# Gated cross-attention block on eight cores: the mask through two 64-row array tiles, the tail of the attention by pairs of tiles, and the output projection in fp16 parts

## Chip, cores and metric

The kernel runs on the 8 cores of one Trainium2 chip. The cores do not talk to each other. The time is the device time of the slowest core, in microseconds (us); lower is better. The engines of a core are TensorE (PE; its weight loads are PEld), VectorE (DVE), ScalarE (ACT), GpSimd (POOL), and SyncE (SP), which here only issues DMAs.

## What is computed

```python
x = x + tanh(g_xattn) * attention(layernorm(x), ctx, ctx, W_q, W_k, W_v, W_o, q_pos, k_pos, mask)
x = x + tanh(g_ffn)   * product_key_ffn(layernorm(x), ...)

# attention: 16 heads of 8, for each of 128 batches of 64 tokens of 128 features
scores = Q K^T / sqrt(8) - slope_h * (q_pos - k_pos);  scores[mask == 0] = -inf
e      = exp(scores - max);   attn = e / (1 + sum(e));   out = (attn V) @ W_o.T
# ffn: a batch norm over ALL 8192 tokens, 2x8x32 key scores, top 8 of pairs, 8 experts for each token
```

The batch norm needs the statistics of the output of the attention over all tokens. So each core computes the attention of all 128 batches (with its own 16 batches first in the order), and then the feed-forward part for its own 16 batches alone.

## The kernel before

**Tiles and groups.** A tile is 128 partitions of tokens, that is 2 batches of 64. There are T = 64 tiles, and 4 of them are a group (NG = 16 groups). Q, K and V are projected by group: on ACT, `k_high`, `q_high`, `v_out`, `c_high` and `x_out` take projections out of PSUM or prepare their inputs; on POOL, `q_low`, `k_low` and `c_low` subtract the fp16 high part. Q and K go through DRAM (`q_d`, `k_d`), and SP reads them back in the layout that the scores need.

**The order.** Each engine runs a program written out by hand, and engines meet by semaphores. PE, DVE and ACT each have a function `step(k)` for k = 0 to T + 3, which interleaves different stages of several tiles. In step k PE does `scores(k)`, `values(k-2)`, `attn_wo(k-4)`, `probs_T(k-1)`, `attn_turn(k-3)`, and then one piece for the projections, by s = k mod 4: `project_q` (s = 0), `project_k` (1), `project_v` (2), or `z_turn` and `x_turn` (3). DVE does the row maximum (L1210), `shifted_scores(k)` (two halves, L1187), `residual(k-4)` (L1203), `attended(k-2)` (L1193, L1195, L1198), and statistics of rows for layer norms (`x2_stats`, `x_stats`); where s = 3 it also does `z_statistics`. ACT does its projection pieces, copies the transposed probabilities of tile k-1 out of PSUM (L760), does the exponentials of tile k (L765) and copies the turned attention of tile k-3 (`attn_out`, L721).

**Scores.** `scores(i)` first writes the mask term into the two PSUM banks 3 and 4 (8 heads each): a full-array bf16 matmul for each bank with the identity as weights and the mask term, broadcast over 8 heads, as moving operand (L900, 512 columns). On it 16 fp16 matmuls accumulate (L906), each of 64 rows of the array and 64 columns, with heads of bank 3 on rows 0 to 63 and heads of bank 4 on rows 64 to 127 in turn. The mask matmul for half n waits until DVE has read bank 3 + n of the tile before.

**Tail of the attention.** `values` multiplies probabilities and V into bank 7. `attended` adds 1 to the sums, takes the reciprocal and multiplies, `attn_turn` transposes the result (fp32) into bank 0, `attn_out` copies it to `aT`, `attn_wo` multiplies it with `WoT` in fp32 (a matmul in two records), and `residual` adds it to X, scaled by the gate.

**POOL.** In iteration g of its loop POOL does, in this order: `ln_variance(g+1)`, which waits for the statistics of the tiles of group g-2 (the last of them tile 4g-5) after the attention, `ln_root(g+1)`, `normalise_z(g-2)`, `q_low(g+2)`, half of `normalise_x(g+3)`, `k_low(g+2)`, the other half, `mask_term(g+1)` (L534, int32 mask to 0 or -1e30 in bf16, which the scores of group g+1 wait for), and `c_low(g+3)`.

Of the kernel before, what the change touches and what calls it, by code (L numbers as in the profile page):

```python
# [14 lines left out]
P = 128  # L15
# [10 lines left out]
XPIECE = 8  # L26
FH, NK, K8 = 8, 32, 8
HI, LO = 128, 8
PACK = 4
G4 = 4  # L30
# [24 lines left out]
CTX_W_SCALE = 2.0 ** 6  # L55
K_SCALE = QK_SCALE / (CTX_SCALE * CTX_W_SCALE)
# [51 lines left out]
def gated_block(nc, x, ctx_T, kpos, mask, g_x, g_f, wq_T, wk_T, wv_T, wo_T, gamma, beta, w_ffn, keys_T,  # L108
                key_in_T, key_out, slope_rows, out):
    x_t = x.rearrange("(i c) s d -> (c s) i d", c=2)  # L110
    mask_t = mask.rearrange("(i c) q k -> (c q) i k", c=2)
# [8 lines left out]
    with es:  # L120
# [61 lines left out]
        maskI = carve([P, T, S], I32)  # L182
# [3 lines left out]
        mb = [carve([P, G4, S], BF16) for _ in range(2)]  # L186
# [17 lines left out]
        den = carve([P, H])  # L204
        aT = carve([P, P])
# [13 lines left out]
        WvP = zcarve([P, 2, D], F16)  # L219

# [48 lines left out]
        attn_T, attn_T_sb, wo_ok, x2_ok = (sem(n) for n in ("attn_T", "attn_T_sb", "wo_ok", "x2_ok"))  # L269
# [29 lines left out]
        def wo_place(i):  # L299

            return PS[:, 7, 2 * P:3 * P] if i < T - 4 else PS[:, 4, 0:P]
# [34 lines left out]
        def _(sp):  # L336
# [4 lines left out]
            def load_mask(n):  # L341
                sp.dma_start(maskI[:, XPIECE * n:XPIECE * n + XPIECE, :],
                             mask_t[:, XPIECE * n:XPIECE * n + XPIECE, :]).then_inc(in_m[n], 16)
# [107 lines left out]
        def _(pool):  # L451
# [79 lines left out]
            def mask_term(g):  # L531
                wait(pool, in_m[G4 * g // XPIECE], 16)
                wait(pool, scores_ok, G4 * (g - 1))
                pool.tensor_scalar(mb[g % 2], maskI[:, G4 * g:G4 * g + G4, :], 0.0, MASKED, ALU.is_equal,  # L534
                                   ALU.mult).then_inc(mask_ok, 1)
# [135 lines left out]
        def _(act):  # L671
# [46 lines left out]
            def attn_out(i):  # L718
                wait(act, attn_T, i + 1)
                wait(act, wo_ok, i)  # L720
                act.activation(aT, PS[:, 0, 0:P], ACT.Copy).then_inc(attn_T_sb, 1)  # L721
# [15 lines left out]
            def step(k):  # L737
# [29 lines left out]
                if 3 <= k < T + 3:  # L767
                    attn_out(k - 3)
# [78 lines left out]
        def _(pe):  # L847
# [44 lines left out]
            def scores(i):  # L892
# [27 lines left out]
            def values(i):  # L920
# [3 lines left out]
                wait(pe, attn_ok, i)  # L924
                wait(pe, x2_ok, min(i - 2, T - 4))
                for p in range(HP):
                    for c in range(2):
                        last = pe.matmul(PS[64 * c:64 * c + 64, 7, 18 * p:18 * p + 18], ET[i % 2][:, p, 64 * c:64 * c + 64],  # L928
                                         Vt[g % VBUFS][:, t, c, p], start=True, stop=True)
                last.then_inc(av_ok, 1)  # L930

            def attn_turn(i):
                pe.wait_ge(attn_ok, i + 1)
                wait(pe, attn_T_sb, i)
                pe.transpose(PS[:, 0, 0:P], attn[:, i % 2].rearrange("p h d -> p (h d)"), idf).then_inc(attn_T, 1)

            def attn_wo(i):
                pe.wait_ge(attn_T_sb, i + 1)
                wait(pe, x2_ok, i)
                pe.matmul(wo_place(i), aT, WoT, start=True, stop=True).then_inc(wo_ok, 1)  # L940
# [24 lines left out]
            def step(k):  # L965
# [14 lines left out]
                if 3 <= k < T + 3:  # L980
                    attn_turn(k - 3)
# [112 lines left out]
        def _(dve):  # L1094
# [9 lines left out]
            def x2_stats(i):  # L1104
                dve.wait_ge(x2_ok, i + 1)
# [72 lines left out]
            first_normalise(2)  # L1178
            dve.wait_ge(gates_ok, 1)
# [273 lines left out]
```

## Time and profile before

| | |
|---|---|
| time, median of 3 runs | 447.43 us (446.29 to 448.96) |
| the profiled execution's own time | 446.03 us |
| its span, slowest core (7) | 443.9 us; the cores lie between 436.6 and 443.9 us |
| busy share of the span | PE 81%, PEld 65%, DVE 85%, ACT 59%, POOL 51% |
| mean granted TensorE clock, core 7 | 0.892 of full speed |
| attention steps | from 36.4 us (first row maximum) to about 303 us |
| feed-forward part | the rest, to the end |

Times in the rows are us from the start of the span, unless marked ns. A row of a timeline or of the chain merges like instructions that follow each other (x16 is sixteen). Instructions overlap: the next one often starts some 80 ns before the last one's end, so the cost of an instruction in a row of them is the distance from its start to the next start. A busy PE is not a PE at its peak, since matmuls are pipelined and their ends are modelled. A bracket such as [0.41 <-PE PS L906] tells for how long the engine was idle before the instruction, and what released it.

### The profile page before, as it was taken

The page shows a single profiled execution, that of the slowest core. Times are in us where ns is not written, and L with a number is a line of the kernel's source. Part 1 is how long each engine was busy: PE and PEld are TensorE (multiplying, and loading weights), DVE is VectorE, ACT ScalarE, POOL GpSimd, SP SyncE. Part 2 cuts the span into 40 slices and gives each one's busy share as a digit, 9 for nine tenths or more (in the row PEclk, how much of TensorE's full clock was granted, in tenths as well). Part 3 has the DMA queues.
Part 4 walks back from the last instruction along what each step waited for, and adds up shares of the span by engine and source line. Part 5 has one row for each costly group of instructions (what it writes and reads, how often), then busy time and mean ns, then how long its engine had stood idle before and what let it go on. Part 6 is the DMA issues. An engine that isn't in the chain of part 4 may idle for free.

```text
span 443.9 us, 15057 instructions; the slowest of 8 cores (436.6 to 443.9 us)
## 1 busy us (share of the span) xinstructions
PE 359.7 (81%) x5684; PEld 288.6 (65%) x5684; DVE 379.3 (85%) x1305; ACT 263.5 (59%) x561; POOL 225.7 (51%) x495
## 2 busy tenths in 40 slices
PE   0448999999999999999999998988695131749885
PEld 0224877887887787787788787778472031639885
DVE  5455888999999999999999899983499999999972
ACT  2154888989888888988988986560474111311110
POOL 5831657677688768768768734425113654100000
PEclk9995999999999999999999999996599555657669
DMA  6648643634643643644533424400000000000000
GB/s 159 128 102 187 194 129 93 172 121 107 158 120 86 180 128 102 158 128 101 140 105 95 124 81 124 154 3 1 1 1 1 1 1 1 1 4 3 13 15 25
DMA packets 61655, 38.24 MB, mean 86 GB/s; under 512 B 15632, under 2 KB 54544, under 8 KB 61584
## 3 DMA queue, kind: packets, MB, share of 16 engines
q1 hardware_dynamic: 61584, 37.28, 31.5%
q8 instruction: 46, 0.75, 0.7%
q14 instruction: 25, 0.20, 0.2%
HBM read 27.82 MB, written 9.18 MB: 83 GB/s over the span
## 4 chain that ended last, share of the span: by engine, by line
PE 39%; DVE 26%; ACT 17%; issue 11%; DMA 3%; POOL 2%; SPq 1%; ACTq 0%; DVEq 0%; POOLq 0%
PE PS L916 8%; PE PS L928 7%; ACT AR L765 5%; DVE A L1267 5%; PE PS L940 5%; ACT AR L708 4%; DVE AR L1337 4%; ACT AR L760 4%; PE PS L861 3%; PE PS L900 3%; PE PS L906 3%; DVE AR L1324 2%; PE PS L1075 2%; PE PS L869 2%; DVE AR L1187 2%
## 5 line engine op out<-in xcount | busy, mean ns | idle before, releaser
L760 ACT ACTIVATE AR<-PS 128x512 f32<-128x512 f32 x128 | 69.8, 596 | 42.8 <-PE PS L916 42.1
L1210 DVE TENSOR_REDUCE AR<-PS 128x16 f32<-128x1024 f32 x64 | 77.8, 1216 | 12.9 <-PE PS L906 12.8
L1187 DVE TENSOR_TENSOR AR<-PS,AR 128x512 f32<-128x512 f32 x128 | 82.5, 686 | 2.2
L928 PE MATMUL PS<-AR 128*64 128x18 f32 x2048 | 71.5, 212 | 6.1 <-DVE attn L1198 2.2
L765 ACT ACTIVATE AR<-AR 128x512 f32<-128x512 f32 x128 | 73.7, 632 | 0.0
L928 PEld LDWEIGHTS PS<-AR 128*64 128x64 f32 x2048 | 65.3, 138 | 10.3 <-ACT AR L760 6.2
L916 PE MATMUL PS<-idf,AR 128*128 128x128 f32 x512 | 67.4, 275 | 0.0
L916 PEld LDWEIGHTS PS<-idf,AR 128*128 128x128 f32 x512 | 58.6, 142 | 0.1
L508 POOL TENSOR_SCALAR AR<-X,ln_mean,ln_rstd 128x128 f32<-128x128 f32 x114 | 49.9, 449 | 1.7
L900 PE MATMUL PS<-AR,idb 128*128 128x512 bf16 x128 | 39.2, 387 | 3.7 <-DMA AR<-q_d 3.5
L906 PEld LDWEIGHTS PS<-AR 64*128 64x128 f16 x1024 | 22.2, 115 | 26.8 <-issue 26.8
L1267 DVE TENSOR_TENSOR A<-AR,iota 128x4096 f16<-128x4096 f16 x16 | 36.9, 2312 | 0.0
L838 ACT ACTIVATE AR<-PS 128x512 f16<-128x512 f32 x16 | 9.4, 596 | 41.2 <-PE PS L1056 41.2
L940 PE MATMUL PS<-AR 128*128 128x128 f32 x128 | 31.5, 328 | 2.3 <-DVE X L1203 0.7
L529 POOL TENSOR_TENSOR A<-AR,A 128x512 f16<-128x512 f32 x13 | 15.2, 1166 | 29.5 <-ACT AR L682 29.5
L906 PE MATMUL PS<-AR 64*128 64x64 f16 x1024 | 29.2, 198 | 0.0
L491 POOL TENSOR_TENSOR ln_pow<-ln_var,minus_half 128x8 f32<-128x8 f32 (+1 forms) x19 | 27.9, 1468 | 1.5
L1056 PEld LDWEIGHTS PS<-AR,A 64*128 64x128 f16 x1024 | 18.6, 114 | 14.4 <-DVE A L1267 12.4
L1025 PE MATMUL PS<-idh,planes 128*128 128x128 f16 x80 | 8.3, 299 | 24.2 <-POOL planes L635 13.3
L1056 PE MATMUL PS<-AR,A 64*128 64x16 f16 x1024 | 19.8, 176 | 9.9 <-DVE AR L1376 8.8
L869 PE MATMUL PS<-A 128*128 128x512 f16 x48 | 14.3, 411 | 14.7 <-DVE A L1159 11.7
L525 POOL TENSOR_TENSOR AR<-AR 128x512 f16<-128x512 f32 x14 | 16.4, 1168 | 18.5 <-ACT AR L688 18.3
(132 smaller groups left out, 755.6 us busy)
## 6 DMA issues: line engine op xcount, KB each, us to landing
AR<-k_d SPq DMA_DIRECT2D x96, 64.0 KB, 2.8
AR<-q_d SPq DMA_DIRECT2D x96, 64.0 KB, 3.2
X<-in_x SPq DMA_DIRECT2D x8, 512.0 KB, 6.7
AR<-in_ctx_T SPq DMA_DIRECT2D x16, 256.0 KB, 5.0
k_d<-AR SPq DMA_DIRECT2D x16, 256.0 KB, 2.2
q_d<-AR SPq DMA_DIRECT2D x16, 256.0 KB, 2.2
AR<-in_mask SPq DMA_DIRECT2D x8, 256.0 KB, 3.6
AR<-kpos_d SPq DMA_DIRECT2D x16, 128.0 KB, 3.4
```

The lines of the kernel that those rows point to most:

```text
L508: pool.tensor_scalar(dst[:, t, :], X[:, G4 * g + t, :], ln_mean[:, n % 2, i:i + 1], ln_rstd[:, n % 2, i:i + 1], ALU.add, ALU.mult).then_in ...
L760: act.activation(e_sb[:, 512 * n:512 * n + 512], PS[:, 5 + n, :], ACT.Copy).then_inc(e_T_sb, 1)
L765: act.activation(e[:, 512 * n:512 * n + 512], e[:, 512 * n:512 * n + 512], ACT.Exp, scale=1.0 / SCORE).then_inc(probs, 1)
L900: pe.matmul(PS[:, 3 + n, :].rearrange("p (h k) -> p h k", k=S), idb, mb[par][:, t].unsqueeze(1).broadcast_to([P, HG, S]), start=True, stop ...
L906: last = pe.matmul(PS[:, 3 + n, S * h:S * h + S], Qp[par][r, h].rearrange("p c s t -> p (c s) t")[:, :, t], Kp[par][r, h, t], start=False, ...
L916: last = pe.transpose(PS[:, 5 + n, c * P:c * P + P], E[i % 2][:, 2 * p:2 * p + 2, :].rearrange("p h k -> p (h k)"), idf)
L928: last = pe.matmul(PS[64 * c:64 * c + 64, 7, 18 * p:18 * p + 18], ET[i % 2][:, p, 64 * c:64 * c + 64], Vt[g % VBUFS][:, t, c, p], start=Tr ...
L940: pe.matmul(wo_place(i), aT, WoT, start=True, stop=True).then_inc(wo_ok, 1)
L1056: last = pe.matmul(PS[:, 2 * (n % RING) + a, 2 * LO * t:2 * LO * t + 2 * LO], A[r, n % A_SLOTS, u, :, k], Bm[p % 2].rearrange("p u c l k - ...
L1187: dve.tensor_tensor(E[i % 2][:, hs, :], PS[:, 3 + n, :].rearrange("p (h k) -> p h k", k=S), rows(smax[:, hs], S), ALU.subtract).then_inc(s ...
L1210: dve.tensor_reduce(smax, PS[:, 3:5, :].rearrange("p b (h k) -> p (b h) k", k=S), AX.X, ALU.max).then_inc(max_ok, 1)
L1267: dve.tensor_tensor(A[:, n % A_SLOTS], of_unit(hi16[:, p], gi).unsqueeze(2).broadcast_to(shape), iota.unsqueeze(1).broadcast_to(shape), AL ...
```

## The change

The mask term is stored the other way round: the host hands in the mask transposed (keys by queries) and twice over the 128 partitions, `mask_T`, so that a tile has 128 instead of 64 values in each partition. In `scores` the mask term is now the weights (64 rows by 128 columns) and a 64x64 identity, broadcast over 8 heads, is the moving operand: half n uses rows 64n to 64n + 63. The int32 mask sits in 3 slots of 8 tiles instead of whole, and its loads wait for a slot.

The tail of the attention works on pairs of tiles. The even and the odd tile share a bank for values, turned attention and projection, and pairs alternate between banks 7 and 0. `attended`, `attn_turn`, `attn_out`, `attn_wo` and `residual` are done once for each pair. The projection becomes three fp16 products for each tile (high by high, high by low, low by high); for it `attn_out` writes the high part with 128x256 elements, a new DVE operation `attn_low` computes the low part, and `WoP` holds the parts of the weights.

The order in a step changes too. PE does `attn_wo` in odd steps k and `attn_turn` (now ahead of `probs_T`) in even ones. DVE does `attn_low`, `attended` and `residual` in odd steps, with `attn_low` between the row maximum and `shifted_scores`; the statistics of two tiles (`x2_stats` of tiles k-6 and k-5, and `x_stats`) are in even steps. ACT does `attn_out` in even steps.

```diff
-        maskI = carve([P, T, S], I32)
+        maskI = carve([P, MASK_SLOTS, XPIECE, P], I32)
-        mb = [carve([P, G4, S], BF16) for _ in range(2)]
+        mb = [carve([P, G4, P], BF16) for _ in range(2)]
...
+        def tail_bank(pr):
+            return (7, 0)[pr % 2]
+        def wo_place(pr):
+            return PS[:, tail_bank(pr), 2 * P:4 * P]
...
             def load_mask(n):
+                wait(sp, mask_ok, XPIECE // G4 * (n - MASK_SLOTS + 1))
+                sp.dma_start(maskI[:, n % MASK_SLOTS], mask_T[:, XPIECE * n:XPIECE * n + XPIECE, :]).then_inc(in_m[n], 16)
...
+            def attn_out(pr):
+                wait(act, attn_T, pr + 1)
+                wait(act, wo_ok, pr)
+                act.activation(aP[:, 0], PS[:, tail_bank(pr), 0:2 * P], ACT.Copy, scale=ATTN_SCALE).then_inc(attn_hi, 1)
...
                 for n in range(NR):
+                    r = slice(64 * n, 64 * n + 64)
                     wait(pe, shifted, 2 * (i - 1) + n + 1)
-                    pe.matmul(PS[:, 3 + n, :].rearrange("p (h k) -> p h k", k=S), idb,
-                              mb[par][:, t].unsqueeze(1).broadcast_to([P, HG, S]), start=True, stop=False, skip_group_check=True)
+                    pe.matmul(PS[:, 3 + n, :].rearrange("p (h k) -> p h k", k=S), mb[par][r, t],
+                              idb[r, r].unsqueeze(1).broadcast_to([64, HG, S]), start=True, stop=False, skip_group_check=True)
...
+            def attn_turn(pr):
+                pe.wait_ge(attn_ok, pr + 1)
+                for j in range(2):
+                    last = pe.transpose(PS[:, tail_bank(pr), P * j:P * j + P], attn[:, j].rearrange("p h d -> p (h d)"), idf)
+                last.then_inc(attn_T, 1)
+            def attn_wo(pr):
+                if pr == 0:
+                    pe.wait_ge(wkv_ok, 3)
+                pe.wait_ge(attn_lo, pr + 1)
+                for j in range(2):
+                    for of_a, of_w in PRODUCTS:
+                        last = pe.matmul(wo_place(pr)[:, P * j:P * j + P], aP[:, of_a, P * j:P * j + P], WoP[:, of_w],
+                                         start=(of_a, of_w) == PRODUCTS[0], stop=(of_a, of_w) == PRODUCTS[-1])
+                last.then_inc(wo_ok, 1)
...
-                if 4 <= k:
-                    attn_wo(k - 4)
+                if 5 <= k and k % 2 == 1:
+                    attn_wo((k - 5) // 2)
+                if 4 <= k < T + 3 and k % 2 == 0:
+                    attn_turn(k // 2 - 2)
                 if 1 <= k < T + 1:
                     probs_T(k - 1)
-                if 3 <= k < T + 3:
-                    attn_turn(k - 3)
...
+            weight_parts(WoP, WoT)
...
+            def attended(pr):
+                dve.wait_ge(av_ok, 2 * pr + 2)
+                o = PS[:, tail_bank(pr), 0:2 * (HD + 1) * H].rearrange("p (t h e) -> p t h e", t=2, e=HD + 1)
+                dve.tensor_scalar(den, o[:, :, :, HD], 1.0, None, ALU.add).then_inc(den_ok, 1)
+                dve.wait_ge(den_ok, 2 * pr + 1)
+                dve.reciprocal(den, den).then_inc(den_ok, 1)
+                dve.wait_ge(den_ok, 2 * pr + 2)
+                wait(dve, attn_T, pr)
+                dve.tensor_tensor(attn, o[:, :, :, 0:HD], rows(den, HD), ALU.mult).then_inc(attn_ok, 1)
+            def attn_low(pr):
+                dve.wait_ge(attn_hi, pr + 1)
+                dve.scalar_tensor_tensor(aP[:, 1], PS[:, tail_bank(pr), 0:2 * P], ATTN_SCALE, aP[:, 0], ALU.mult,
+                                         ALU.subtract).then_inc(attn_lo, 1)
...
+                if k % 2 == 1 and 5 <= k:
+                    attn_low(k // 2 - 2)
                 if k < T:
                     shifted_scores(k)
...
+                if k % 2 == 1 and 3 <= k < T + 2:
+                    attended(k // 2 - 1)
+                if k % 2 == 1 and 5 <= k:
+                    residual(k // 2 - 2)
                 if s == 0:
                     wait(dve, var_ok, min(g + 1, NG + 1))
-                if 4 <= k:
-                    x2_stats(k - 4)
+                if k % 2 == 0 and 6 <= k < T:
+                    for i in (k - 6, k - 5):
+                        x2_stats(i)
```

## Rows read from the trace of the kernel before

**Rows 1.** Busy time by stretch: PE, PEld, DVE, ACT, POOL, then clock, DMA share, GB/s

```profile
140.00:180.00 40.00, 39.68 (x661) 32.21 (x659) 38.13 (x94) 34.19 (x76) 31.09 (x64) 1.00 0.45 127
...
265.94:292.46 26.52, 23.80 (x422) 19.60 (x418) 25.24 (x59) 15.18 (x34) 10.50 (x31) 1.00 0.40 118
```

**Rows 2.** The chain that ended last: start, length, what

```profile
153.79 0.86 PE PS L861 x2
...
156.93 0.87 PE PS L916 x8
...
157.91 0.65 PE PS L869 x3
...
194.59 0.68 PE PS L878 x12
```

**Rows 3.** Timeline of PE: start, length, line, output and input, count

```profile
34.73 1.01 PE L900 MATMUL PS<-AR,idb 128*128 128x512 bf16 x2 [3.54 <-DMA AR<-q_d]
...
155.01 0.45 PE L906 MATMUL PS<-AR 64*128 64x64 f16 x16
155.39 1.11 PE L928 MATMUL PS<-AR 128*64 128x18 f32 x32
156.44 0.49 PE L940 MATMUL PS<-AR 128*128 128x128 f32 x2
156.76 1.04 PE L916 MATMUL PS<-idf,AR 128*128 128x128 f32 x8
...
158.39 0.59 PE L900 MATMUL PS<-AR,idb 128*128 128x512 bf16 x2
158.92 0.45 PE L906 MATMUL PS<-AR 64*128 64x64 f16 x16
```

**Rows 4.** Timeline of DVE, steps 0 and 1 of a group and the next group's start

```profile
151.22 1.21 DVE L1210 TENSOR_REDUCE AR<-PS 128x16 f32<-128x1024 f32 x1
...
155.51 1.22 DVE L1210 TENSOR_REDUCE AR<-PS 128x16 f32<-128x1024 f32 x1 [0.41 <-PE PS L906]
156.76 1.29 DVE L1187 TENSOR_TENSOR AR<-PS,AR 128x512 f32<-128x512 f32 x2
157.97 0.34 DVE L1203 SCALAR_TENSOR_TENSOR X<-PS,gates,X 128x128 f32<-128x128 f32 x1
158.23 0.17 DVE L1193 TENSOR_SCALAR AR<-PS 128x16 f32<-128x16 f32 x1
...
158.92 0.29 DVE L1108 BATCH_NORM_STATS2 ln_in<-X 128x6 f32<-128x128 f32 x1
159.12 0.28 DVE L1102 BATCH_NORM_STATS2 ln_in<-X 128x6 f32<-128x128 f32 x1
...
167.02 0.68 DVE L1144 BATCH_NORM_STATS2 z_stats<-PS 128x6 f32<-128x512 f32 x1
167.61 1.21 DVE L1210 TENSOR_REDUCE AR<-PS 128x16 f32<-128x1024 f32 x1
```

**Rows 5.** Groups of DVE instructions with 256 elements: busy us, mean ns, idle before

```profile
L1382 DVE SCALAR_TENSOR_TENSOR AR<-PS,gates,X 128x256 f32<-128x256 f32 x4 | 1.9, 481 | 4.0 <-PE PS L1075 4.0
L1138 DVE SCALAR_TENSOR_TENSOR AR<-PS,AR 128x256 f16<-128x256 f32 x4 | 1.5, 419 | 1.6 <-ACT AR L686 1.6
```

**Rows 6.** Timeline of POOL in the same group

```profile
151.14 0.21 POOL L474 TENSOR_TENSOR ln_mean<-ln_in 128x8 f32<-128x8 f32 x1
...
160.81 1.18 POOL L525 TENSOR_TENSOR AR<-AR 128x512 f16<-128x512 f32 x1 [1.35 <-ACT AR L688]
...
162.93 1.10 POOL L534 TENSOR_SCALAR AR<-AR 128x256 bf16<-128x256 int32 x1
166.41 1.16 POOL L529 TENSOR_TENSOR A<-AR,A 128x512 f16<-128x512 f32 x1 [2.38 <-ACT AR L682]
```

**Rows 7.** Timelines of ACT and of the queue of SP in the same group

```profile
163.53 1.62 ACT L708 ACTIVATE AR<-PS 64x256 f32<-64x256 f32 x4
```

```profile
154.51 4.71 SPq L381 DMA_DIRECT2D AR<-q_d  x6
```

More of the change, by code:

```diff
@@ L26 @@
 XPIECE = 8
+MASK_SLOTS = 3
 FH, NK, K8 = 8, 32, 8
@@ L268, in gated_block @@
         e_T, e_T_sb, av_ok, den_ok, attn_ok = (sem(n) for n in ("e_T", "e_T_sb", "av_ok", "den_ok", "attn_ok"))
-        attn_T, attn_T_sb, wo_ok, x2_ok = (sem(n) for n in ("attn_T", "attn_T_sb", "wo_ok", "x2_ok"))
+        attn_T, attn_hi, attn_lo, wo_ok, x2_ok = (sem(n) for n in ("attn_T", "attn_hi", "attn_lo", "wo_ok", "x2_ok"))
         z_T, z_sb, z_stat, bn_ok = (sem(n) for n in ("z_T", "z_sb", "z_stat", "bn_ok"))
@@ L766, in step @@
                                        scale=1.0 / SCORE).then_inc(probs, 1)
-                if 3 <= k < T + 3:
-                    attn_out(k - 3)
+                if 4 <= k < T + 3 and k % 2 == 0:
+                    attn_out(k // 2 - 2)
             for k in range(T + 4):
@@ L923, in values @@
                 pe.wait_ge(v_sb, g + 1)
-                wait(pe, attn_ok, i)
-                wait(pe, x2_ok, min(i - 2, T - 4))
+                if i % 2 == 0:
+                    wait(pe, x2_ok, i // 2 - 1)
+                at = (HD + 1) * H * (i % 2)
                 for p in range(HP):
                     for c in range(2):
-                        last = pe.matmul(PS[64 * c:64 * c + 64, 7, 18 * p:18 * p + 18], ET[i % 2][:, p, 64 * c:64 * c + 64],
-                                         Vt[g % VBUFS][:, t, c, p], start=True, stop=True)
+                        last = pe.matmul(PS[64 * c:64 * c + 64, tail_bank(i // 2), at + 18 * p:at + 18 * p + 18],
+                                         ET[i % 2][:, p, 64 * c:64 * c + 64], Vt[g % VBUFS][:, t, c, p], start=True, stop=True)
                 last.then_inc(av_ok, 1)
[L932 to L940, printed above, removed]
+            def attn_turn(pr):
[12 more added lines that the diff above has]
+                last.then_inc(wo_ok, 1)
             def ffn_keys():
@@ L1188, in shifted_scores, with residual @@
                                       rows(smax[:, hs], S), ALU.subtract).then_inc(shifted, 1)
[L1190 to L1203 removed]
+            def attended(pr):
[3 more added lines that the diff above has]
+                dve.wait_ge(den_ok, 2 * pr + 1)
+                dve.reciprocal(den, den).then_inc(den_ok, 1)
+                dve.wait_ge(den_ok, 2 * pr + 2)
[5 more added lines that the diff above has]
+                                         ALU.subtract).then_inc(attn_lo, 1)
+            def residual(pr):
+                dve.wait_ge(wo_ok, pr + 1)
+                xi = X[:, 2 * pr:2 * pr + 2, :]
+                dve.scalar_tensor_tensor(xi, wo_place(pr).rearrange("p (t d) -> p t d", t=2), gates[:, 2:3], xi, ALU.mult,
                                          ALU.add).then_inc(x2_ok, 1)
@@ L1215, in step @@
                     c_low(2)
-                if 4 <= k < T:
-                    residual(k - 4)
-                if 2 <= k < T + 2:
-                    attended(k - 2)
-                if k >= T:
-                    residual(k - 4)
+                if k % 2 == 1 and 3 <= k < T + 2:
+                    attended(k // 2 - 1)
+                if k % 2 == 1 and 5 <= k:
+                    residual(k // 2 - 2)
                 if s == 0:
                     wait(dve, var_ok, min(g + 1, NG + 1))
-                if 4 <= k:
-                    x2_stats(k - 4)
-                for i in ((k,), (k,), (k, k + 1), ())[s]:
-                    if i + 2 * XPIECE < T:
+                if k % 2 == 0 and 6 <= k < T:
+                    for i in (k - 6, k - 5):
+                        x2_stats(i)
+                if k == T + 1:
+                    for i in range(T - 6, T - 2):
+                        x2_stats(i)
+                if k == T + 3:
+                    for i in range(T - 2, T):
+                        x2_stats(i)
+                if k % 2 == 0 and k + 2 * XPIECE < T:
+                    for i in (k, k + 1):
                         x_stats(i + 2 * XPIECE)
@@ L1423, in laid_out @@
         "kpos": kpos.reshape(T, 2, S).transpose(1, 0, 2).reshape(B, S),
-        "mask": mask,
+        "mask_T": np.tile(mask.reshape(T, 2, S, S).transpose(3, 0, 1, 2).reshape(S, T, P), (2, 1, 1)),
         "g_xattn": inputs["g_xattn"],
```

37 lines of the change are left out of this document (10 added, 27 removed).

## Prediction

> **What bounds the kernel now.** I read busy time by stretch first. In the attention, PE is busy for 39.7 of 40 us and DVE for 38.1, at the full granted clock [rows 1]: two engines are nearly full, so what counts is the loop between them. The timelines give the period: the row maximum of a group's first tile starts at 151.22 and the next group's at 167.61, so a group of four tiles takes 16.39 us [rows 4]. The chain of waits runs mostly through PE.
>
> PE's work in a group, start to start: values 1.05 (155.39 to 156.44), the fp32 projection 0.32, eight transposes 0.87 with 0.11 for the ninth, mask 0.53 (158.39 to 158.92), scores 0.38 [rows 2, 3]. That is 3.26 for a tile. The pieces by group are 0.86 (project_q), 0.65, 0.68 and, at 0.11 a transpose, 0.88 for z_turn and x_turn [rows 2]: 3.07. The sum is 16.1 of 16.39.
>
> DVE's work, start to start: maximum 1.25, both shifts 1.21, residual 0.26, attended 0.69, each statistic 0.20, z_statistics 0.59 [rows 4]. In a group: 4 x 3.41 + 8 x 0.20 + 0.59 = 15.8. DVE is idle for 0.5 us in a group, 0.41 of it ahead of the maximum at 155.51.
>
> The last two groups have no projections. From the maximum of tile 56 (265.94) to that of tile 63 (292.46) DVE is busy for 25.2 of 26.5 us [rows 1]; its sum is 7 x 3.61 + 0.59 = 25.9. There DVE is the bound.
>
> **The mask matmuls.** Before: two of 512 columns one after the other, 0.53 with the change to the 64-row tiles of the scores behind them; at 2.4 GHz 512 columns are 0.213, so 0.43 is streaming and 0.10 the change of shape. After: the two stand on different rows and banks. No row shows a 512-column pair in that form. The nearest is the scores: 16 matmuls of 64 columns would need 0.427 us one after another at 2.4 GHz, yet with the fill behind the last one in it the whole run shows 0.45, and the next kind starts 0.38 after the first [rows 3]. So the two row tiles run side by side. I take 0.10 + 0.22 = 0.32 for the pair, a gain of 0.21 a tile; the other bound is 0.53, no gain.
>
> The Trainium skill (TensorEngine Tiling (Array Packing), Key Properties) says that a change of tiling mode drains the array, and that different tiles run in parallel. The 0.10 agrees with the first. The rule speaks against mixing shapes; here the change of shape only moves from behind the mask to ahead of it, three in a tile as before, so by the rule too the sum stays.
>
> **PE in an odd step.** I call R the start of the row maximum. Values start at R - 0.12 and end at R + 0.93 [rows 3, 4]. Now attn_wo waits for attn_low, and this stands on DVE behind the maximum: the maximum holds DVE for 1.14 (1.22 less the usual overlap of 0.08), attn_low has the form of L1138, 0.42 [rows 5], and a hand-over costs about 0.05. So attn_wo starts at R + 1.62, and PE stands still for 0.69. Queued behind it are probs_T, which ACT's copies wait for, and the projection piece. This wait is new. attn_wo is 6 matmuls of the form of L878 (12 in 0.68): 0.34, with 0.05 for the return to fp32, against 2 x 0.32 for a pair before. probs_T ends at R + 2.88. With project_k (s = 1) 3.53, mask 0.32, scores 0.38, and 0.12 to the next R: 4.35. With z_turn and x_turn (s = 3): 4.58.
>
> DVE in an odd step: 1.14, attn_low 0.34, shifts 1.21, attended 0.69 + 0.17 for twice the elements = 0.86, residual 0.40 (form of L1382, 0.48 less 0.08 [rows 5]): 3.95, with z_statistics 4.54. So PE sets s = 1, and s = 3 is a tie.
>
> **An even step.** PE: values to R + 0.93, two transposes 0.22, probs_T 0.87 (2.02), then project_q 0.86 or project_v 0.68, mask, scores, 0.12: 3.70 (s = 0) and 3.52 (s = 2). DVE: 1.25 + 1.21 + four statistics 0.80 = 3.26, covered.
>
> PE's loop is 3.70 + 4.35 + 3.52 + 4.58 = 16.15, 0.24 under now: the gains, 0.84 for the mask and 0.5 for the projection, go into two waits of 0.69; the rest comes from stalls behind ACT. DVE's own sum is 2 x 3.95 + 2 x 3.26 + 0.59 = 15.0.
>
> **POOL's loop.** mask_term handles 512 instead of 256 elements. At 256 it takes 1.10; a small operation takes 0.21 [rows 6], so 0.9 grows with the elements: I take 2.0 (bounds 1.1, nothing grows, and 2.2, all does). Until now it ended at 164.03, and the next mask matmul comes 0.9 ahead of 167.61: 2.7 us of cover. But ln_variance starts POOL's round, and the statistics that it waits for move from step 4g-1 to the end of step 4g: R + 1.25 + 1.21 + 0.20 + 0.28 = R + 2.94, where POOL began at 151.14, R - 0.08, so far. From there to the mask term is 162.93 - 151.14 - 1.35 (a wait for ACT that goes) = 10.44. So mask_ok comes at R + 2.94 + 0.10 + 10.44 + 2.0 + 0.10 = 15.58, and mask 0.22 (the array is idle, no change of shape to pay; 0.05 for the start), scores 0.38 and 0.12 give a period of 16.35. That is above PE's 16.15: a late mask_ok is next. The likeliest period is 16.35, against 16.39; over about 13 groups -0.5 us.
>
> Covered: c_low waits for ACT for 2.38 [rows 6]. The operand loads of the next group end at 154.51 + 4.71 and some 3 us for landing, about 162.4, 4 us ahead of need [rows 7]; q_low and k_low come about 2 us later and push q_to_dram, k_to_dram and these loads on SP by as much, which fits. The mask loads double in bytes in longer runs; a load is due half a round of POOL or more later, and its slot wait is for a term two groups back, done by then. ACT's longest step (s = 3) has v_out and c_high, 163.53 to about 166.4 [rows 6, 7], 2.85 us; attn_out left it for even steps, as one operation of 256 elements, and its copies for values end about when PE needs them. The parts of Wo (two DVE operations) lie in the wait for the first scores.
>
> **The ends.** Tiles 0 and 1 run at half clock: their mask pair takes 1.01 us at 34.73, on the path after the wait for q_d [rows 3]; side by side it saves 0.4 each: -0.8. In the last seven steps, without x_stats, an even step is bound by the second shift: 2.46 + 0.08 + 0.05, mask 0.22, scores 0.38, 0.12: 3.31. Odd ones are 3.95 on DVE. 4 x 3.31 + 3 x 3.95 + 0.59 = 25.7; with the 0.65 that 26.52 holds beyond DVE's sum, 26.3: -0.2. The last pair has attn_low and wider operations in its chain, but the second half of its old chain, tile 63 behind tile 62, merges: +0.1.
>
> **Sum.** -0.5 - 0.8 - 0.2 + 0.1 = -1.4 us. The profiled execution took 446.03 (span 443.9), 1.4 under the median of 447.43; on the median it gives 446.0.
>
> **Rivals.** A measurement of this kernel can tell about 0.5% (2.2 us) from no change.
> 1. *As forecast*, the wait for attn_low and late mask_ok eat the gain, period 16.25 to 16.5: 444 to 448. Chance 0.50.
> 2. *mask_ok is early enough* (term under 1.8 us, or POOL's round shorter when ACT is never late): PE's loop of 16.15 or a little less binds, -0.24 to -0.35 x 13 - 0.8 - 0.2: 441.5 to 443.5. For it: POOL's prices are one row each. Chance 0.20.
> 3. *Evacuation is the bound*: the wait for attn_low costs nothing and DVE's 15.0 sets the pace, -1.35 x 13 - 1: about 429. Against it: 1.05 of values cannot cover 1.14 + 0.42. The Trainium skill (the same page, PSUM Bottleneck) says that after tiling the copies out of PSUM may become the bottleneck; DVE's 38.1 of 40 us points that way, my loop does not. Chance 0.06.
> 4. *Slower: the two mask matmuls do not overlap*, because for 512 columns the second waits for the first or its weights load late. Then PE's loop is 16.15 + 0.84 = 17.0: +0.6 x 13 and no gain at the start: about 455. It decides from a pair slot of about 0.40 on, where the loop passes 16.39 with the ends counted. Against it: the scores. Chance 0.12.
> 5. *POOL is slower than its rows*: wider mask term at 2.2 and more, or DVE and ACT lateness added to its round: period 16.55 to 16.8, 448.5 to 452. Chance 0.12.
>
> Range: 442 to 452 leaves out 3, 4 and a part of 2. Faster by over 0.5% (under 445.2): rivals 2, 3 and a sixth of 1, 0.34. Slower (over 449.7): 4, most of 5 and a little of 1, 0.23. Within: 0.43.
>
> **What would show it.** In the profile after: PE idle of about 0.7 us behind values in each odd step, released by attn_low; L900's two matmuls starting together, and the scores 0.22 behind them; L534 at 2.0 us; PE waiting for L534 once in a group; group period 16.35; DVE's busy share down. The prediction is wrong if PE does not wait for attn_low, if the second mask matmul starts 0.2 behind the first, or if POOL's round starts other than 3 us into the group.

## The result: 1.7% slower, and the profile after

The changed kernel took 456.22 us (median of five runs, 452.31 to 459.34), the kernel before 447.92 (446.29 to 449.66) beside it on the same chip: a ratio of 1.017 with a 95% interval of 1.0133 to 1.0208, +7.6 us. Forecast were 446.0 and a range of 442 to 452: wrong in sign, and out of the range. The profiled execution took 452.31, with a span of 450.2 on core 7. Times here are medians of all executions, while the ratios leave out those in the slower state that every kernel falls into at times.

**The attention** came out nearly as worked out. By stretch (span; busy PE, PEld, DVE, ACT, POOL; clock, DMA share, GB/s), the stretch that the first of [rows 1] shows of before:

```profile
140.00:180.00 40.00, 36.64 (x673) 30.51 (x672) 37.00 (x78) 33.93 (x70) 32.20 (x61) 1.00 0.51 134
```

PE's busy time fell from 39.68 to 36.64 and DVE's from 38.13 to 37.00 of 40 us; both now stand still part of the time. Where, the timelines of the two show (core 7, as all rows without another core), in steps 0 and 1 of the group that starts at 151.60; DVE first, against [rows 4]:

```profile
151.60 1.21 DVE L1232 TENSOR_REDUCE AR<-PS 128x16 f32<-128x1024 f32 x1
...
155.43 1.23 DVE L1232 TENSOR_REDUCE AR<-PS 128x16 f32<-128x1024 f32 x1 [0.53 <-PE PS L914]
156.57 0.41 DVE L1219 SCALAR_TENSOR_TENSOR AR<-PS,AR 128x256 f16<-128x256 f32 x1
156.90 1.28 DVE L1204 TENSOR_TENSOR AR<-PS,AR 128x512 f32<-128x512 f32 x2
...
158.31 0.35 DVE L1212 RECIPROCAL AR<-AR 128x32 f32<-128x32 f32 x1
...
159.70 1.22 DVE L1232 TENSOR_REDUCE AR<-PS 128x16 f32<-128x1024 f32 x1 [0.18 <-PE PS L914]
...
163.31 1.22 DVE L1232 TENSOR_REDUCE AR<-PS 128x16 f32<-128x1024 f32 x1 [0.29 <-PE PS L914]
...
167.92 1.21 DVE L1232 TENSOR_REDUCE AR<-PS 128x16 f32<-128x1024 f32 x1
```

PE in the same steps, against [rows 3]:

```profile
155.32 1.11 PE L937 MATMUL PS<-AR 128*64 128x18 f32 x32
157.04 0.51 PE L953 MATMUL PS<-A,AR 128*128 128x128 f16 x6 [0.61 <-DVE AR L1219]
157.39 1.04 PE L924 MATMUL PS<-idf,AR 128*128 128x128 f32 x8
158.27 0.81 PE L876 MATMUL PS<-A 128*128 128x512 f16 x3
159.01 0.39 PE L908 MATMUL PS<-idb,AR 64*128 64x512 bf16 x2
159.24 0.42 PE L914 MATMUL PS<-AR 64*128 64x64 f16 x16
...
166.58 0.60 PE L863 MATMUL PS<-idf,AR 128*128 128x128 f32 x4
167.12 0.39 PE L908 MATMUL PS<-idb,AR 64*128 64x512 bf16 x2
```

The mask pair (L908) takes 0.23 from its start to that of the scores, 0.53 before: the two row tiles run side by side. PE waits 0.61 for attn_low (L1219) behind values (L937). In the last step, 163.31 to 167.92, DVE has no idle time. The group takes 167.92 - 151.60 = 16.32 us; this time of a group is called the period below. Its mean over ten groups (tiles 8 to 48) is 16.38, and 16.45 before. Those ten hold a slower first one (16.87 and 16.97); from tile 32 to tile 48 the period is 16.33 after and 16.38 before. POOL, against [rows 6]:

```profile
154.66 0.21 POOL L480 TENSOR_TENSOR ln_mean<-ln_in 128x8 f32<-128x8 f32 x1 [2.73 <-DVE ln_in L1123]
...
165.05 1.95 POOL L541 TENSOR_SCALAR AR<-AR 128x512 bf16<-128x512 int32 x1
```

Its round starts 3.06 into the group and its mask term ends at 167.00, 0.12 ahead of the mask matmul at 167.12. That gap is no slack: it is 0.11 to 0.13 in each of the ten groups from 100 to 250 us, and it is 0.10 where PE demonstrably stands idle for the term (experiment 5, fp32 pairs). No idle time of PE shows here only because x_turn (L863) ahead of it ends at the same moment. So POOL's loop is on the path. The view of the waits between 60 and 250 us (total, times, longest):

```profile
ACT AR L767 <- PE PS L924: 24.6, 33, 1.7
POOL ln_mean L480 <- DVE ln_in L1123: 24.6, 11, 2.8
...
PE PS L953 <- DVE AR L1219: 14.1, 23, 0.6
```

**The end of the attention** holds the loss. The timelines of POOL show its round for z_turn(14), from the first instruction to the normalised rows. Before:

```profile
296.29 0.20 POOL L474 TENSOR_TENSOR ln_mean<-ln_in 128x4 f32<-128x4 f32 x1 [10.05 <-DVE ln_in L1108]
...
300.21 1.74 POOL L508 TENSOR_SCALAR AR<-X,ln_mean,ln_rstd 128x128 f32<-128x128 f32 x4
```

After:

```profile
302.63 0.21 POOL L480 TENSOR_TENSOR ln_mean<-ln_in 128x4 f32<-128x4 f32 x1 [12.58 <-DVE ln_in L1123]
...
306.54 1.74 POOL L514 TENSOR_SCALAR AR<-X,ln_mean,ln_rstd 128x128 f32<-128x128 f32 x4
```

PE in the same stretch, before first (z_turn is L889 and L896, ffn_keys L948 and L963):

```profile
302.75 0.73 PE L940 MATMUL PS<-AR 128*128 128x128 f32 x2 [0.43 <-ACT AR L721]
303.27 1.06 PE L889 MATMUL PS<-idf,AR 128*128 128x128 f32 x4
304.12 6.88 PE L948 MATMUL PS<-A 128*128 128x32 f32 x32
310.81 1.09 PE L889 MATMUL PS<-idf,AR 128*128 128x128 f32 x4
```

After:

```profile
303.24 0.82 PE L953 MATMUL PS<-A,AR 128*128 128x128 f16 x6 [1.06 <-DVE AR L1219]
308.43 1.09 PE L896 MATMUL PS<-idf,AR 128*128 128x128 f32 x4 [4.37 <-POOL AR L514]
309.31 6.87 PE L963 MATMUL PS<-A 128*128 128x32 f32 x32
316.00 1.09 PE L896 MATMUL PS<-idf,AR 128*128 128x128 f32 x4
```

In the two kernels the last projection starts within 0.5 us of the same moment. Then PE waits 4.37 us for POOL, and everything queued behind is late by 5.2: z_turn(14), the 32 matmuls of ffn_keys, which need nothing of that round, z_turn(15), and the batch statistics over both, which open the rest of the kernel. DVE's row of them, before:

```profile
312.67 0.59 DVE L1240 BATCH_NORM_AGGREGATE bn<-z_stats 128x2 f32<-128x96 f32 x1
```

After:

```profile
317.86 0.59 DVE L1269 BATCH_NORM_AGGREGATE bn<-z_stats 128x2 f32<-128x96 f32 x1
```

Below, "the tail" is the time from the maximum of tile 63 to the aggregation. It is 26.0 us on all eight cores after. Before it is 20.1 to 20.6 on cores 3 to 7, and 18.4 on cores 0 to 2.

**Why POOL starts late.** In the kernel before, x2_stats(59), the last of group 14, is in step 63. The diff handles the statistics by pairs in even steps under `6 <= k < T`, so its last call is in step 62, for tiles 56 and 57. Those of tiles 58 to 61 all stand in step 65, behind attended(31) and residual(30). Step 64 is in no branch. The prediction used this very rule for POOL's loop, but only for groups in mid-flow.

### The profile page after: what moved, and what is told of

Its sections match the earlier page's. It is cut to its first block, busy times and chain, and to the rows that moved or that the text cites. A ratio compares the mean times of both kernels' runs of the same rounds, so it can differ in the third digit from the quotient of the medians.

```text
span 450.2 us, 14810 instructions; the slowest of 8 cores (446.6 to 450.2 us)
## 1 busy us (share of the span) xinstructions
PE 342.7 (76%) x5748; PEld 279.1 (62%) x5748; DVE 372.1 (83%) x1212; ACT 261.5 (58%) x529; POOL 240.3 (53%) x495
## 4 chain that ended last, share of the span: by engine, by line
PE 35%; DVE 30%; ACT 16%; issue 11%; DMA 3%; POOL 3%; SPq 0%; ACTq 0%; DVEq 0%; POOLq 0%
PE PS L937 8%; PE PS L924 7%; ACT AR L767 6%; DVE A L1296 5%; ACT AR L715 4%; DVE AR L1366 4%; PE PS L868 3%; DMA X<-in_x 3%; DVE AR L1232 3%; ACT AR L772 3%; PE PS L944 2%; DVE AR L1353 2%; PE PS L1090 2%; PE PS L876 2%; PE PS L908 2%
## 5 line engine op out<-in xcount | busy, mean ns | idle before, releaser
L937 PE MATMUL PS<-AR 128*64 128x18 f32 x2048 | 71.3, 212 | 6.8 <-DVE X L1225 2.5
L937 PEld LDWEIGHTS PS<-AR 128*64 128x64 f32 x2048 | 65.4, 138 | 11.4 <-ACT AR L767 8.6
L924 PEld LDWEIGHTS PS<-idf,AR 128*128 128x128 f32 x512 | 57.1, 142 | 0.2
L480 POOL TENSOR_TENSOR ln_mean<-ln_in 128x8 f32<-128x8 f32 (+1 forms) x19 | 4.1, 215 | 61.7 <-DVE ln_in L1123 54.0
L914 PEld LDWEIGHTS PS<-AR 64*128 64x128 f16 x1024 | 28.0, 113 | 6.6 <-issue 0.5
L541 POOL TENSOR_SCALAR AR<-AR 128x512 bf16<-128x512 int32 x16 | 31.2, 1953 | 1.4
L953 PE MATMUL PS<-A,AR 128*128 128x128 f16 x192 | 16.6, 224 | 20.0 <-DVE AR L1219 20.0
L908 PE MATMUL PS<-idb,AR 64*128 64x512 bf16 x128 | 26.9, 393 | 4.9 <-DMA AR<-q_d 4.0
L497 POOL TENSOR_TENSOR ln_pow<-ln_var,minus_half 128x8 f32<-128x8 f32 (+1 forms) x19 | 27.9, 1467 | 1.5
L715 ACT ACTIVATE AR<-PS 64x256 f32<-64x256 f32 x64 | 25.3, 396 | 0.6
```

The lines of the kernel that those rows point to most:

```text
L715: last = act.activation(Vt[g % VBUFS][64 * h2:64 * h2 + 64, :, c, :, (HD + 1) * h2:(HD + 1) * h2 + HD], src[:, :, :, h2, :], ACT.Copy, sca ...
L914: last = pe.matmul(PS[:, 3 + n, S * h:S * h + S], Qp[par][r, h].rearrange("p c s t -> p (c s) t")[:, :, t], Kp[par][r, h, t], start=False, ...
L924: last = pe.transpose(PS[:, 5 + n, c * P:c * P + P], E[i % 2][:, 2 * p:2 * p + 2, :].rearrange("p h k -> p (h k)"), idf)
L937: last = pe.matmul(PS[64 * c:64 * c + 64, tail_bank(i // 2), at + 18 * p:at + 18 * p + 18], ET[i % 2][:, p, 64 * c:64 * c + 64], Vt[g % VB ...
```

## The experiments

All ratios are against the kernel before, with 95% intervals. The names T and g are those of the code. Periods are means over the ten groups from tile 8 to tile 48, as above, unless called steady. The steady period, from tile 32 to tile 48, agrees within 0.02 us on seven or eight of the cores, but for the fp32 pairs:

| kernel | steady period, us |
|---|---|
| before | 16.38 |
| changed; experiments 1 and 3; attn_wo late; statistics in odd steps | 16.33 |
| fp32 pairs | 16.22 to 16.27 |
| fp32 pairs, statistics in odd steps | 16.12 |
| the same, c_high late | 15.88 |
| mask part alone | 16.11 |
| mask part alone, c_high late | 15.77 |

**1. Group 14's statistics at step 64.** One pair moved in the changed kernel, nothing else:

```diff
-                if k % 2 == 0 and 6 <= k < T:
+                if k % 2 == 0 and 6 <= k <= T:
                     for i in (k - 6, k - 5):
                         x2_stats(i)
                 if k == T + 1:
-                    for i in range(T - 6, T - 2):
+                    for i in range(T - 4, T - 2):
                         x2_stats(i)
```

> The changed kernel, with the layer-norm statistics of tiles 58 and 59 taken in step 64 instead of step 65 (behind the other two of their four). Theory A (the loss is the late start of GpSimd's last rounds, 302.63 against 296.29 us, for which TensorE waits 4.4 us ahead of its last transposes): GpSimd starts its round behind step 64's statistics, about 5.5 us earlier, the time falls by 5 to 7 us, to 0.5% below or level with the kernel before (ratio 0.995 to 1.002). Theory B (the loss lies in the longer chain of the last pair, attn_low and the wider operations): the statistics are taken earlier but the end moves by less than 1.5 us, ratio 1.013 or more. Theory C (the loss is a lower TensorE clock in the feed-forward part): no change, 1.017.

Measured: 448.87 us, 1.0014 (0.9984 to 1.0044). The tail is 20.2 to 21.3 us instead of 26.0, while the period stays at 16.38. On core 7 PE no longer waits ahead of z_turn(14):

```profile
302.29 0.82 PE L953 MATMUL PS<-A,AR 128*128 128x128 f16 x6 [0.93 <-DVE AR L1219]
302.91 1.06 PE L896 MATMUL PS<-idf,AR 128*128 128x128 f32 x4
303.76 6.87 PE L963 MATMUL PS<-A 128*128 128x32 f32 x32
```

One pair of 0.2 us instructions, one step earlier, gives the loss back.

**2. The same lateness alone, put into the kernel before:**

```diff
-                if 4 <= k:
+                if 4 <= k < T - 2 or k >= T + 2:
                     x2_stats(k - 4)
+                if k == T + 1:
+                    for i in range(T - 6, T - 2):
+                        x2_stats(i)
```

> The kernel before, with one thing of the change: the statistics of tiles 58 to 61 are taken in step 65 instead of steps 62 to 65. Theory A: the last rounds of GpSimd start 4 to 6 us later, and the time grows by 5 to 7 us (ratio 1.011 to 1.016), although mask, pairs and products are as before. Theories B and C: within 0.3% of the kernel before.

Measured: 455.71 us, 1.0149 (1.0102 to 1.0196); tail 25.0 on every core, steady period 16.38 as before, and the same wait ahead of z_turn(14):

```profile
301.96 1.08 PE L889 MATMUL PS<-idf,AR 128*128 128x128 f32 x4 [4.71 <-POOL AR L508]
```

So neither the pairs nor the mask nor the fp16 products are needed for the loss.

**3. The late round stays, ffn_keys goes ahead of it** (changed kernel; TensorE's queue only):

```diff
+                if k == T + 3:
+                    ffn_keys()
                 if s == 3 and g >= 2:
                     wait(pe, v_sb, min(NG, g + 3))
...
                 step(k)
-            ffn_keys()
             z_turn(NG - 1, 2)
```

> The changed kernel as it is, but for the order of TensorE's queue in its very last step: the 32 matmuls of ffn_keys stand ahead of z_turn(14) instead of behind it. Nothing else moves, the statistics still come two steps late. Theory A (the loss is at the end: GpSimd's round for z_turn(14) starts 6.3 us later, and ffn_keys, which needs nothing of it, is queued behind the transposes that wait 4.37 us for it): ffn_keys now fills that wait. It starts near 303.7 us instead of 309.5 on core 7 and ends near 310.4; z_turn(14) follows, and z_turn(15) waits only for GpSimd's last round, whose end stays at 313.1, instead of 316.0: bn_aggr near 315.0 instead of 317.86, some 2.9 us less on every core, and the stretch from the maximum of tile 63 to bn_aggr 23.1 instead of 26.0. Ratio near 1.010 to 1.011 where the changed kernel has 1.017; what remains against the kernel before is the lateness of the last GpSimd round itself. Rival B (the loss is in the attention, or in the clock behind it): ffn_keys' place changes nothing, 1.016 to 1.018.

Measured: 451.41 us, 1.0094 (1.0058 to 1.0129); tail 23.0 to 23.2 on every core. On core 7:

```profile
299.00 0.82 PE L953 MATMUL PS<-A,AR 128*128 128x128 f16 x6 [1.06 <-DVE AR L1220]
299.62 6.98 PE L963 MATMUL PS<-A 128*128 128x32 f32 x32
306.41 1.09 PE L896 MATMUL PS<-idf,AR 128*128 128x128 f32 x4
308.95 1.11 PE L896 MATMUL PS<-idf,AR 128*128 128x128 f32 x4 [1.45 <-POOL AR L514]
```

The wait of 4.37 is filled, and a wait of 1.45 for POOL's last round is left: 2.8 us less, as theory A said. So on core 7 about half of the 5.8 us comes from what is queued behind the wait on PE; the other half stays.

**4. The mask part alone** on the kernel before (the new layout of the mask, the two row tiles, the wider term; attention untouched):

```diff
+                    r = slice(64 * n, 64 * n + 64)
                     wait(pe, shifted, 2 * (i - 1) + n + 1)
-                    pe.matmul(PS[:, 3 + n, :].rearrange("p (h k) -> p h k", k=S), idb,
-                              mb[par][:, t].unsqueeze(1).broadcast_to([P, HG, S]), start=True, stop=False, skip_group_check=True)
+                    pe.matmul(PS[:, 3 + n, :].rearrange("p (h k) -> p h k", k=S), mb[par][r, t],
+                              idb[r, r].unsqueeze(1).broadcast_to([64, HG, S]), start=True, stop=False, skip_group_check=True)
```

> The kernel before with the mask part alone: transposed mask, two 64-row tiles, 3 slots. Theory of the prediction (0.21 us less of TensorE in each tile, TensorE at 16.1 us was the bound with VectorE at 15.8 close behind): the group period falls from 16.39 to about 16.0, held there by VectorE, GpSimd has cover because its round starts at the old place; with 0.8 us at the start, 5 to 6 us less, ratio 0.987 to 0.990. Rival (the mask pair never was on the path, since its second half waits for the shift of the tile before): under 1.5 us, ratio 0.997 or more.

Measured: 444.81 us, 0.9907 (0.9874 to 0.994). The period is 16.18 to 16.22 on five cores and 16.35 on three, not the 16.0 that was expected: PE waits ahead of values for ACT's copies, 5.7 us in 12 times. The mask's gain is real; in the whole change the other parts take it back. With c_high moved to the end of ACT's step as well:

> The mask part alone (as e3_mask_only), with ScalarE's c_high (1.2 us) moved to the end of its step, behind the copies, the exponentials and attn_out. Theory Q (the step with v_out and c_high on ScalarE is what held e3 at 16.19 instead of 16.0): the values' wait of 0.4 us for the copies goes and the period falls to 15.9, held by VectorE; ratio 0.98 to 0.985. If VectorE held it already, nothing changes: 0.989 to 0.992.

Measured: 443.72 us, 0.9895 (0.9849 to 0.9942), periods 16.09 to 16.41: the time is not told apart from that of the mask alone. But the wait for the copies is gone on all eight cores, and the steady period is 15.77, 0.34 less: ACT's long step did hold the mask alone, as the expectation's first branch had it. What hides most of it is one slow place, first POOL (core 7), then PE:

```profile
116.78 1.16 POOL L529 TENSOR_TENSOR A<-AR,A 128x512 f16<-128x512 f32 x1 [3.05 <-ACT AR L683]
117.89 2.22 POOL L560 MEMSET planes<- 128x2560 f16 x1
...
130.47 1.95 POOL L535 TENSOR_SCALAR AR<-AR 128x512 bf16<-128x512 int32 x1
```

```profile
132.52 0.39 PE L902 MATMUL PS<-idb,AR 64*128 64x512 bf16 x2 [1.36 <-issue]
```

c_low (L529) now waits 3.05 for c_high, and in this round the first of two memsets of 2.22 us, which POOL does once for the feed-forward part, stands behind it. The whole next round is late by that, and its mask term ends at 132.42, 0.10 ahead of the mask matmul. With the mask part alone the same memset stands behind a wait of 1.50, and its group takes 16.1. Here that group takes 17.5 to 17.7 us on every core, and the next one 16.0 to 18.9; why the latter differs by core is open. This account is read from the timelines; no run moved the memsets.

**5. Where the mask's gain goes.** Five kernels, all with the statistics of group 14 in time. attn_wo behind probs_T in odd steps takes away PE's wait for attn_low:

```diff
-                if 5 <= k and k % 2 == 1:
-                    attn_wo((k - 5) // 2)
...
                     probs_T(k - 1)
+                if 5 <= k and k % 2 == 1:
+                    attn_wo((k - 5) // 2)
```

> As e1_stats_early, with attn_wo behind probs_T in odd steps instead of ahead of it, so that TensorE does not wait for attn_low. Theory 1 (GpSimd's round, 15.4 us to the mask term and 0.9 to the next maximum, holds the period at 16.3 by itself): the 0.7 us waits of TensorE go, but it waits for the mask term instead, and the period stays within 0.1 of 16.3. Theory 2 (the wait for attn_low is what holds the period): it falls to about 15.7, where VectorE's and ScalarE's steps hold it, 8 us less in all.

Measured: 449.8 us, 1.0 (0.9974 to 1.0025); period 16.39 on six cores, 16.56 on two. PE no longer waits for attn_low but for residual, ahead of values (7.7 us, 12 times), and 3.1 to 3.9 us by core ahead of the mask matmuls, which start 0.10 after the end of the mask term; the period has not moved, as theory 1 said. In the next kernel the pairs are projected in fp32 (no attn_low, two matmuls for a pair that wait only for ACT's copy):

```diff
-                pe.wait_ge(attn_lo, pr + 1)
+                pe.wait_ge(attn_hi, pr + 1)
                 for j in range(2):
-                    for of_a, of_w in PRODUCTS:
-                        last = pe.matmul(wo_place(pr)[:, P * j:P * j + P], aP[:, of_a, P * j:P * j + P], WoP[:, of_w],
-                                         start=(of_a, of_w) == PRODUCTS[0], stop=(of_a, of_w) == PRODUCTS[-1])
+                    last = pe.matmul(wo_place(pr)[:, P * j:P * j + P], aT[:, P * j:P * j + P], WoT, start=True, stop=True)
```

> As e1_stats_early, with the projection of the pairs in fp32 as before: ScalarE copies the turned attention whole, there is no attn_low, and attn_wo is two fp32 matmuls that wait for that copy alone. Theory of the prediction (the wait for attn_low costs TensorE 0.7 us in each odd step): the wait goes, fp32 costs 0.3 us more than the six fp16 products, VectorE gets 0.34 back in each odd step; TensorE's and VectorE's loops fall to 15.3, but GpSimd's round keeps 16.3, so ratio 0.998 to 1.001, with the tail about 0.5 us shorter. Rival (the fp16 products pay): the time grows by 0.5 us a group, ratio 1.015.

Measured: 447.18 us, 0.9972 (0.994 to 1.0003); period 16.28 on four cores. PE now waits ahead of the mask matmuls (its waits on core 7, 60 to 250 us):

```profile
PE PS L908 <- issue: 6.1, 10, 0.7
```

The ten waits are those for the first tile of a group. The row does not name what ends them, but the timelines of POOL and PE do:

```profile
160.00 1.95 POOL L541 TENSOR_SCALAR AR<-AR 128x512 bf16<-128x512 int32 x1
```

```profile
162.05 0.39 PE L908 MATMUL PS<-idb,AR 64*128 64x512 bf16 x2 [0.70 <-issue]
```

The mask term ends at 161.95 and the mask matmul starts 0.10 later; it is 0.10 or 0.11 in all ten. In the third, with the fp16 products as in the change, the statistics stand at the end of each odd step, so that POOL's round begins in the step before:

```diff
-                if k % 2 == 0 and 6 <= k < T:
-                    for i in (k - 6, k - 5):
...
+                if k % 2 == 1 and 5 <= k:
+                    for i in (k - 5, k - 4):
                         x2_stats(i)
```

> The changed kernel with the layer-norm statistics of a pair (x2_stats of tiles k-5 and k-4) taken at the end of the same odd step that does its residual, for all pairs. GpSimd's round then starts at about R - 0.1 us again instead of R + 3.1, and its last rounds early too. Theory (GpSimd's late start and TensorE's wait for attn_low stand at the same 16.3): GpSimd's limit goes, but attn_low's wait stays and VectorE's step s = 3 grows by 0.4 to 4.9 us, so the period rises to about 16.5; the tail falls to 20 to 21 us; ratio 1.000 to 1.005. Rival (GpSimd's late start alone is what ate the gain): period 16.0, ratio under 0.993.

Measured: 451.88 us, 1.0104 (1.0054 to 1.0153). In its waits (core 0) POOL stands for ACT again, no longer for the statistics, and PE for attn_low as before:

```profile
POOL A L535 <- ACT AR L689: 17.3, 12, 2.5
...
PE PS L953 <- DVE AR L1219: 14.1, 23, 0.7
```

The period is still 16.38, where 16.5 was expected, and the ratio is above the expected 1.000 to 1.005: the last seven steps grew from 26.0 to 27.9, as the statistics now lengthen odd steps that DVE already fills. On core 7 DVE has no idle time in the odd step from 158.78 to 163.90, 5.1 us:

```profile
158.78 1.22 DVE L1232 TENSOR_REDUCE AR<-PS 128x16 f32<-128x1024 f32 x1 [0.43 <-PE PS L914]
...
163.90 1.21 DVE L1232 TENSOR_REDUCE AR<-PS 128x16 f32<-128x1024 f32 x1
```

So what holds this kernel can be DVE's own odd step as well as PE's wait in it. The fourth does both, fp32 pairs and statistics in odd steps:

> As e11_odd_stats, with the projection of the pairs in fp32 (no attn_low, so no wait for it). Both limits are gone. Theory: TensorE 3.70 + 3.91 + 3.52 + 4.14, VectorE 2.9 + 4.0 + 2.9 + 4.6; the larger of each gives 15.8, 0.6 less than before over 13 groups, with a tail of 20 us: ratio 0.977 to 0.984. If ScalarE's step with v_out and c_high holds it, period 16.1 and ratio 0.987 to 0.991.

Measured: 446.87 us, 0.9987 (0.9952 to 1.0022); period 16.19 on every core. The period is near the 16.1 of the expectation's second branch, but the ratio missed both branches (0.977 to 0.984, 0.987 to 0.991); the last seven steps took 26.8 us instead of 25.8, and the rest of the difference is open. This closes a square of four kernels, in steady periods: 16.33 with both limits, 16.22 to 16.27 without attn_low, 16.33 with POOL early, 16.12 without either. So POOL's late round and the odd step with attn_low stand within 0.1 us of each other, and taking one away shows the other. The square does not tell PE's wait for attn_low from the 0.34 us that attn_low takes of DVE, since fp32 removes both. The wait that is left on PE is for ACT's copies:

```profile
PE PS L937 <- ACT AR L767: 7.7, 12, 1.1
```

with v_out and c_high in one step. c_high behind the step's copies:

> As e12_fp32_odd_stats, with c_high at the end of ScalarE's step. If ScalarE's long step holds e12, the period falls by 0.2 or more against e12; if not, it stays within 0.1 of e12.

Measured: 446.75 us, 0.994 (0.9904 to 0.9975), periods 16.13 to 16.44 by core. In the mean over ten groups the expected 0.2 shows on no core. In the steady period it shows on all: 15.88 instead of 16.12. POOL's memsets cost the same slow place as in experiment 4, a group of 17.0 to 17.3 and one of 16.3 to 19.2 behind it.

**6. The mask term first in POOL's list.** This was to give it more room, on top of attn_wo behind probs_T, and in a second kernel on top of the fp32 pairs with c_high late:

```diff
+                if g + 1 < NG:
+                    mask_term(g + 1)
                 if g + 2 < NG:
                     k_low(g + 2)
-                if g + 1 < NG:
-                    mask_term(g + 1)
```

> As e4_wo_late (attn_wo behind probs_T), and GpSimd does mask_term ahead of k_low in its round, so that the mask term is ready 2 us earlier. Theory P (GpSimd's round holds the period): the 0.4 us wait ahead of the mask matmul goes and the period falls from 16.34 to about 15.9, ratio 0.986 to 0.990. Theory Q (ScalarE's long step holds it as well: its copies of the transposed probabilities stand behind v_out and c_high, and the values wait for them): the wait ahead of the mask matmul goes, and the wait of the values for the copies grows by as much; period 16.3, ratio 0.998 to 1.002.

> As e9_pairs_fp32, with GpSimd's mask_term ahead of k_low and ScalarE's c_high at the end of its step: the three loops that could hold 16.3 are all loosened. If the account of the loops is right, the period falls to 15.4 to 15.7 and the time to 0.975 to 0.983 of the kernel before. If a fourth thing holds it, the period stays above 16.

Measured: 457.88 us, 1.0192 (1.015 to 1.0234), and 454.0, 1.0125 (1.0078 to 1.0172): periods of 16.95 to 17.3 and 17.0 to 17.5. The first missed both theories, the second the account that it was made for. The waits of the first kernel (its slowest core, 3) hold a line that those of the changed kernel lack:

```profile
PE PS L863 <- POOL AR L514: 8.5, 9, 1.3
```

The order of POOL's round has no slack. What went behind the mask term is the second half of normalise_x, and x_turn (L863) waits for it, about 1 us in each group; in the second kernel this wait is 14.3 us in 11 times on core 7. The wait ahead of the mask matmuls is gone, so the mask term did come early enough. The account that mask_ok alone was short of room on POOL fell with these runs.

## Why the prediction was wrong, point by point

- **The mask matmuls** (0.53 to 0.32 for a tile): right. The pair's slot is 0.22 to 0.23, and the row of the pair is 0.39 long, as long as that of one of the two: they start together, and 0.10 for the change of shape stands ahead of it: project_k's three matmuls of 512 columns at 2.4 GHz are 0.64, and the mask pair starts 0.74 behind their start (158.27 to 159.01). The Trainium skill (TensorEngine Tiling (Array Packing), Key Properties) says that different tiles may load and multiply in parallel and that a change of mode drains the array; by both, the trace agrees. Rival 4 is out.
- **PE in an odd step** (a new wait of 0.69 for attn_low, steps of 4.35 and 4.58): right. The wait is 0.61 in the row, 14.1 us in 23 times; the steps took 4.27 and 4.61, the even ones 3.83 and 3.61 where I had 3.70 and 3.52. In the last step DVE is as full as PE (4.61), the tie that the prediction named.
- **POOL's loop** (mask term 2.0 us, round at R + 2.94, period 16.35): right. Measured are 1.95, R + 3.06 and a steady period of 16.33. PE gets the mask term just in time once in a group, without idle time of its own, as its other work takes as long. I had put that work at 16.15; its steps sum to 16.32, so PE's loop was mis-sized by 0.17, 0.13 of it in the step s = 0.
- **The other ends.** The half-clock mask at the start: with the mask alone, the four tiles after the first maximum went from 15.6 to 14.9 us on most cores; in the change only to 15.3 (median), and the next four took 0.1 to 0.6 more than before on six cores. I had put -0.8. The last seven steps: +0.2 (25.77 to 25.97 on most cores) where I had -0.2. I had started from the 26.52 of core 7, which is the one core of the kernel before that is not at 25.8.
- **The last pair, "+0.1": the step that failed.** It counted the chain of the last pair and left out POOL's round for group 14, whose statistics the diff moves past two steps. I had worked out that very move for mid-flow, where a round had 2.7 us of cover, and did not follow it to `k == T + 1`. Measured on core 7: +5.8 for the tail, on cores 0 to 2 +7.6. The pair's chain itself costs about 1 us, not 0.1: with the statistics in time the tail is 21.0 to 21.3 on seven of the eight cores, against 20.1 to 20.6 on those cores of the kernel before that ran it at the same clock, and with both late it is 26.0 against 25.0 in experiment 2.

The sum by what was measured: about -0.7 to -0.9 for the attention's thirteen groups (0.05 steady, 0.07 in the mean), +0.2 for the last steps, about -0.3 and +0.4 for the first two groups, and +5.8 to +7.6 for the tail, where I had -1.4 altogether. (The first maximum stands at 32.5 to 37.1 us before and 34.1 to 37.4 after, by core, which is too loose to read a start from.) The aggregation starts 6.8 us later on the mean of the cores (309.9 to 316.7). Core 7 loses 1.1 us more behind it, in a part of the kernel that the diff doesn't touch; why is open.

No rival described the loss. Rival 5 reached 452 through a slower POOL in every group; here POOL was late once, and the tail made it count in full. In the middle a late round has the next group's work beside it; at the end nothing follows that could fill PE.

**A version that beats both** is the mask part alone, 0.9907 (0.9874 to 0.994) of the kernel before. The whole change, with the statistics in time, comes to no change (1.0014).

**Open:** what the kernels with c_high late would take if POOL's two memsets stood where nothing waits for the round behind them; and what the first groups lose in the changed kernel. No run was made for either.

## What to carry to other kernels

A diff that gives work to every second step needs its guard read at both borders: list, for the last group, in which step each producer now stands and who waits for it, and look in the queue of the waiting engine for work behind it that needs nothing of it. When two loops come within 0.1 us of each other, taking away one shows little; the pair of experiments shows more. A fixed gap between a producer's end and its consumer's start, the same in group after group, tells of a limit even where the consumer has no idle time. A list without slack on an engine can't be reordered for free: ask what the moved item pushes back. And a mean over groups can hide a gain behind one slow place: read the groups one by one.

## What the runs showed that I had not expected

- **The clock.** ffn_keys is the same 32 matmuls in all cases. Before, on core 0, they took 3.66 us, and on core 7 6.88. The stretches show the clock that goes with it (the third figure from the end), first core 0 of the kernel before:

```profile
303.00:306.00 3.00, 3.00 (x28) 2.91 (x27) 0.41 (x1) 0.00 (x0) 2.51 (x9) 1.00 0.00 0
```

Core 7 of the same kernel:

```profile
303.00:306.00 3.00, 3.00 (x16) 3.00 (x15) 1.34 (x3) 0.00 (x0) 1.31 (x8) 0.50 0.01 3
```

PE's waits ahead are alike (0.69, 0.71 and 0.43 us on both), and still one core keeps 2.4 GHz and the other falls to 1.2. After, with 4.4 to 4.7 us of standing still ahead, all eight cores ran them at 1.2 GHz (6.87 and 6.88). So long a wait is not needed for it: in experiment 1 the last wait ahead is 0.93, and seven cores took 6.87 or 6.88, one 6.41. The three cores that had kept 2.4 GHz before are those that lost 7.6 us, not 5.8; 1.8 of the 3.2 us comes out, as z_turn(15) waited 1.84 for POOL there.
- **Twice as wide is not twice as dear.** A reciprocal took 0.25 us for 16 elements and 0.35 for 32; the mask term of POOL 1.10 for 256 and 1.95 for 512. The first gives back 0.15 for each pair of tiles; in the second, 256 elements more cost 0.85.
